# First score maxima in the drain, the second sequence's front in the last tile's step and the drain, value matmuls ahead of the probabilities in steps with a maximum

## What was changed

The second sequence's front moves from the drain's end and the first `max` steps to the last tile's step (`stat`) and the drain (`apply`, `pre`, `qk`, `split`, `load`); the first `max` step is in the last tile's step, and the drain holds the next five at other places. The first sequence's `pre`, `qk`, `split` and `load` come up to a tile earlier, and `sums` moves to the drain. The fronts of the third and fourth sequence are placed anew in `early` and `late`. The second stacked keys and the second normalised input get other memory, with the waits to match. In `probs` steps that still have a `max` behind them, `values1` is issued ahead of the probabilities' matmuls. The weight chunks are issued at other steps, in another order.

```diff
--- before.py
+++ after.py
@@ -155,7 +155,7 @@
 
         half_st = H1 * SEQ // 2
         qst = [stack(region_a, 0), stack(region_b, half_st), stack(region_r, 0), stack(region_b, 0)]
-        kst = [stack(region_a, 2 * HP * KZW), stack(region_b, 3 * half_st), stack(region_r, half_st), stack(region_b, 2 * half_st)]
+        kst = [stack(region_a, 2 * HP * KZW), stack(region_a, HP * KZW), stack(region_r, half_st), stack(region_b, 2 * half_st)]
         pt = [region_r[:, 4096 + i * 2048:4096 + (i + 1) * 2048].rearrange("p (h t) -> p h t", h=4) for i in range(2)]
 
         def parts_at(region, at):
@@ -163,7 +163,7 @@
 
         qk_parts = [parts_at(region_r, 6656)] + [parts_at(region_b, 4 * half_st)] * (BATCH - 1)
         wv_raw, bv_raw = region_r[:, 2048:3072], region_r[:, 3072:4096]
-        z1, xn1 = y[0], hT[0]
+        z1, xn1 = y[0], [hT[0], region_r[:, 0:SEQ], hT[0], hT[0]]
         qk_late = [pts[0][:, i * 4:(i + 1) * 4, :].rearrange("p h q -> p (h q)") for i in range(2)]
         qk_f = [[rot_b[:, i * SEQ:(i + 1) * SEQ] for i in range(2)]] + [qk_late] * (BATCH - 1)
         v1 = [pts[1][:, :, :].rearrange("p h q -> p (h q)").rearrange("p (t h g) -> p t h g", t=NT, h=H1),
@@ -272,10 +272,9 @@
 
 
             n = BATCH * 16
-            early = {6: (("qk", 1),), 7: (("val", 1),), 8: (("split", 1),), 9: (("stat", 2),), 10: (("load", 1),),
-                     11: (("apply", 2),), 12: (("pre", 2),), 14: (("qk", 2),), 15: (("val", 2),), 16: (("split", 2),),
-                     17: (("load", 2), ("stat", 3)), 19: (("apply", 3),), 21: (("pre", 3),)}
-            late = {2: (("qk", 3),), 4: (("split", 3),), 6: (("load", 3),), 17: (("val", 3),), 50: (("rstat", 0),), 52: (("rapply", 0), ("rstat", 1)),
+            early = {7: (("val", 1),), 8: (("stat", 2),), 10: (("apply", 2),), 14: (("pre", 2),), 16: (("qk", 2),),
+                     17: (("val", 2),), 18: (("split", 2),), 20: (("load", 2),)}
+            late = {1: (("stat", 3),), 3: (("apply", 3),), 6: (("pre", 3),), 8: (("qk", 3),), 9: (("split", 3),), 13: (("load", 3),), 17: (("val", 3),), 50: (("rstat", 0),), 52: (("rapply", 0), ("rstat", 1)),
                     53: (("rpre", 0),), 54: (("rapply", 1), ("rstat", 2)), 55: (("rpre", 1), ("route", 0)),
                     57: (("rapply", 2), ("route", 1)), 58: (("rpre", 2), ("scale", 0)),
                     60: (("route", 2), ("scale", 1)), 62: (("scale", 2),)}
@@ -343,7 +342,9 @@
                 yield from early.get(i, ())
                 if t == 0:
                     yield from of(BLOCKS, ("y_att", k))
-                yield from l1({27: "stat", 28: "apply", 31: "sums"}.get(i))
+                yield from l1({27: "stat", 28: "apply"}.get(i))
+                if i == NTILES - 1:
+                    yield from l1("stat", b=1)
                 if t == 1:
                     yield from of(BLOCKS, ("ff_stats", k))
                 yield from of(NTILES, ("vals", i), ("heads", i + 1), ("masks", i + 1))
@@ -354,7 +355,7 @@
                 if t == 3:
                     yield from of(BLOCKS, ("stream", k + 3))
                 yield from fronts.get(i, ())
-                yield from l1({29: "pre", 30: "wv"}.get(i))
+                yield from l1(*{28: ("pre",), 29: ("split", "load"), 30: ("wv",)}.get(i, ()))
                 yield from of(NTILES, ("rotsum", i + 2))
                 if t == 1:
                     yield from of(BLOCKS, ("ff_rstd", k))
@@ -370,42 +371,45 @@
                 yield from of(NTILES, ("oT", i), ("qk", i + 4))
                 if i == NTILES - 1:
                     yield "up", HC * k + 1
+                    yield from l1("max")
                 yield "wo", i
                 if t == 1:
                     yield from of(BLOCKS, ("ff_apply", k))
-                if i == 29:
+                if i == 28:
                     yield from l1("qk")
-                if i == 30:
-                    yield from l1("split", "load")
                 yield from of(NTILES, ("rot", i + 3))
             b, m = BLOCKS - 1, HC * BLOCKS
-            yield from (("y_att", b), ("shift", b), ("ff_stats", b), ("ff_rstd", b), ("up", m - 4), ("ff_apply", b),
-                        ("hnT", b))
             yield from l1("zero")
             yield from l1("zero", b=1)
-            yield from l1("max")
+            yield from l1("apply", b=1)
+            yield "y_att", b
+            yield from l1("pre", b=1)
+            yield "shift", b
+            yield from l1("max", i=1)
+            yield from (("ff_stats", b), ("ff_rstd", b), ("up", m - 4))
+            yield from l1("qk", b=1)
+            yield "ff_apply", b
+            yield from l1("sums")
+            yield "hnT", b
+            yield from l1("split", b=1)
             yield "down", b - 1
-            yield from l1("max", i=1)
-            yield "base", b
-            yield "up", m - 3
+            yield from l1("max", i=2)
+            yield from (("base", b), ("up", m - 3))
             yield from l1("val")
-            yield from l1("max", i=2)
+            yield from l1("max", i=3)
             yield "up", m - 2
-            yield from l1("stat", b=1)
-            yield from l1("max", i=3)
+            yield from l1("load", b=1)
+            yield from l1("max", i=4)
             yield from (("up", m - 1), ("to_exp", m - 1))
-            yield from l1("apply", b=1)
-            yield from l1("max", i=4)
+            yield from l1("max", i=5)
             yield "down", b
-            yield from l1("pre", b=1)
-            yield from l1("max", i=5)
 
         ln_no, ln_applied = {}, []
         stats_of = {"fapply": "fstat", "napply": "nstat", "ff_apply": "ff_stats", "apply": "stat", "rapply": "rstat"}
         for what, n in layer_steps():
             if what == "l1":
                 what, n, i = n
-                l1_bank[what, n, i] = {"pre": 2, "qk": 0}.get(what, 4) if n == 0 else 4
+                l1_bank[what, n, i] = {"pre": 2, "qk": 6 if n else 0}.get(what, 4)
             if what in ("fstat", "nstat", "ff_stats", "stat"):
                 ln_no[what, n] = len(ln_no)
             if what in ("fapply", "napply", "ff_apply", "apply"):
@@ -484,8 +488,8 @@
                     sp.dma_start(v_off[p][0:WIN, t], v_al[p][WIN:P, t - 1]).then_inc(v_off_in[t], 16)
                 sp.dma_start(v_off[p][WIN:P, t], v_al[p][0:WIN, t]).then_inc(v_off_in[t], 16)
 
-            gu_chunks = [("gu", 2 * c) for c in (2, 3, 7, 8, 9, 10, 11, 0, 1, 4, 5, 6, 12, 13, 14, 15)]
-            chunks = gu_chunks[:14] + [("down", 8 * c) for c in range(4)] + gu_chunks[14:]
+            order = (7, 8, 9, 10, 11, 12, 13, 0, 1, 5, 6, None, 2, 3, 4, None, None, None, 14, 15)
+            chunks = [("down", 8 * order[:n].count(None)) if c is None else ("gu", 2 * c) for n, c in enumerate(order)]
 
             def l1(what, b, i):
                 g = 16 * b + i
@@ -493,10 +497,10 @@
                     sp.wait_ge(S["rotated"], NTILES)
                     sp.dma_start(wv_raw, A["wv"]).then_inc(T["wv_in"], 16)
                     sp.dma_start(bv_raw, A["bv"].partition_broadcast(P)).then_inc(T["wv_in"], 16)
-                if what == "probs" and g % 3 == 1 and chunks:
+                if what == "probs" and g % 16 in (0, 2, 4, 6, 12, 14) and chunks:
 
                     kind, e0 = chunks.pop(0)
-                    sp.wait_ge(T["ex"], g)
+                    need(sp, T["ex"], g)
                     if (kind, e0) == ("gu", 28):
                         sp.wait_ge(T["pv"], 8 * (BATCH - 1))
                         sp.wait_ge(T["v_sb"], BATCH)
@@ -518,8 +522,10 @@
                         sp.dma_start(parts_dram[z, :, :, :].rearrange("r p t -> p r t"), qk_parts[b][z]).then_inc(T["stored"], 16)
                 if what == "load":
                     sp.wait_ge(T["stored"], 32 * (b + 1))
-                    if b == 0:
-                        sp.wait_ge(S["o_mm"], NTILES - NT)
+                    if b < 2:
+                        sp.wait_ge(S["o_mm"], NTILES - (0 if b else NT))
+                    if b == 2:
+                        sp.wait_ge(T["v_mm"], b)
                     for row, at_q, at_k, n in RUNS:
                         for z, (st, at) in enumerate(((qst, at_q), (kst, at_k))):
                             sp.dma_start(st[b][row * DK:(row + n) * DK, :, :],
@@ -806,9 +812,9 @@
                         a.wait_ge(T["w_in"], 5 * 16)
                         a.wait_ge(T["q_bias"], 1)
                     a.wait_ge(T["xn_mm"], b + 1)
-                    if b:
-                        a.wait_ge(T["v_mm"], b)
-                    act_(xn1[:, :], bank(l1_bank[what, b, i]), ACT.Identity, scale=gb1[:, 0:1], bias=gb1[:, 1:2])\
+                    if b > 1:
+                        a.wait_ge(T["v_mm"], 2 * b - 3)
+                    act_(xn1[b][:, :], bank(l1_bank[what, b, i]), ACT.Identity, scale=gb1[:, 0:1], bias=gb1[:, 1:2])\
                         .then_inc(T["xn_sb"], 1)
                 if what == "qk":
                     if b == 1:
```

(11 more changed lines are left out.)

## The computation

```python
x = x + _L0_attn_ref(_layernorm(x), ...)
x = x + _L0_ffn_ref(_layernorm(x), ...)      # 2 layers x 4 sequences = 8 blocks; 4 tiles of 128 tokens each
x = x + _L1_attn_ref(_layernorm(x), ...)     # the attention below
x = x + _L1_ffn_ref(_layernorm(x), ...)      # shared expert + 32 routed experts

def _L1_attn_ref(x, Wq, bq, Wk, bk, Wv, bv, gamma, beta):    # H = 8 heads, dk = 16, S = 512
    ...                                                      # xn = layer norm of x
    q = (xn @ Wq + bq).reshape(B, S, H, dk).transpose(0, 2, 1, 3)
    k = (xn @ Wk + bk).reshape(B, S, H, dk).transpose(0, 2, 1, 3)
    v = (xn @ Wv + bv).reshape(B, S, H, D).transpose(0, 2, 1, 3)
    ...                                                      # scores = q k / sqrt(dk)
    p = jax.nn.softmax(scores, axis=-1)
    att = jnp.einsum('bhst,bhtd->bhsd', p, v)
    out = att.reshape(S, B, D, H).sum(axis=-1).reshape(B, S, D)
    return out
```

## The kernel as it stood

| what | before |
|---|---|
| the profiled execution's own time | 735.15 us |
| span of its trace | 733.3 us |
| TensorE (PE) busy | 610.7 us, 83% |
| VectorE (DVE) busy | 528.1 us, 72% |
| ScalarE (ACT) busy | 368.6 us, 50% |
| GpSimd (POOL) busy | 314.8 us, 43% |
| granted TensorE clock, mean | 0.943 of full speed |
| maxima, L1175 on DVE | 64 of 1219 ns, 76.2 us; DVE idle before them 35.9 us |
| exponentials, L842 on ACT | 64 of 1027 ns, 64.5 us; ACT idle before them 35.2 us |
| granted clock 440-460, 460-480, 480-500, 500-520 us | 1.00, 0.74, 0.75, 0.93 |

### Its profile

How to read it: one execution, slowest core, us unless ns; L and a number is a source line. 1 busy time by engine, 2 the same in 40 slices (tenths; PEclk the granted TensorE clock), 3 DMA queues, 4 the chain that set the end, 5 groups by cost and what they waited for, 6 DMA issues and landing times. The chain is left out here.

```text
span 733.3 us, 14244 instructions
## 1 busy us (share of the span) xinstructions
PE 610.7 (83%) x5188; PEld 357.7 (49%) x5189; DVE 528.1 (72%) x979; ACT 368.6 (50%) x598; POOL 314.8 (43%) x286
## 2 busy tenths in 40 slices
PE   3767787999999999999998867588889887669991
PEld 3335555667667676676765644222323344424540
DVE  5768878898887988879897457677577365637772
ACT  0223332675765757657575513246465772036760
POOL 2764546546455464555672333321000010636772
PEclk9878999999999999999999999869999999889996
DMA  8231010101011010010101240678332610112224
GB/s 267 55 102 52 16 31 9 30 16 24 17 23 31 16 24 16 23 31 16 24 23 66 63 67 6 129 160 204 99 115 88 257 63 0 33 50 61 70 62 133
DMA packets 31872, 47.15 MB, mean 64 GB/s; under 512 B 5520, under 2 KB 21948, under 8 KB 30524
## 3 DMA queue, kind: packets, MB, share of 16 engines
q1 hardware_dynamic: 30268, 43.09, 22.3%
q0 software_dynamic: 1536, 3.16, 1.3%
HBM read 29.12 MB, written 9.46 MB: 53 GB/s over the span
## 5 line engine op out<-in xcount | busy, mean ns | idle before, releaser
L612 POOL TENSOR_TENSOR rnorm<-ssum_c,neg_half 128x16 f32<-128x16 f32 x32 | 94.4, 2951 | 109.0 <-DVE ssum_c L1015 107.3
L1175 DVE TENSOR_REDUCE mneg<-ps 128x2 f32<-128x1024 f32 x64 | 76.2, 1219 | 35.9 <-PE ps L1620 35.7
L624 POOL TENSOR_TENSOR region_r<-region_b,region_d 128x512 f32<-128x512 f32 x64 | 82.8, 1316 | 38.9 <-DVE region_b L1020 38.4
L842 ACT ACTIVATE region_r<-ps 128x1024 f32<-128x1024 f32 x64 | 64.5, 1027 | 35.2 <-PE ps L1633 35.2
L590 POOL TENSOR_TENSOR var_eps<-mv,eps 128x4 f32<-128x4 f32 x20 | 8.0, 402 | 145.3 <-DVE mv L957 145.3
L744 ACT ACTIVATE region_a<-ps 128x1024 f32<-128x1024 f32 x32 | 32.8, 1025 | 64.4 <-PE ps L1405 64.4
L1404 PE MATMUL ps<-region_d,hT 128*128 128x512 f32 x64 | 38.4, 686 | 20.6 <-DVE region_b L1020 19.7
L729 ACT ACT_TABLE_LOAD x39 | 50.0, 1283 | 1.4 <-PEq L1869 0.7
L1020 DVE TENSOR_TENSOR region_b<-ps,rnorm 128x1024 f32<-128x1024 f32 x32 | 39.1, 1222 | 11.9 <-POOL rnorm L612 11.1
L1518 PE MATMUL ps<-region_a,region_d 128*114 128x512 f32 x96 | 45.6, 597 | 0.3 <-ACT region_a L761 0.3
L1490 PEld LDWEIGHTS ps<-region_d,oT 128*128 128x128 f32 x256 | 34.9, 199 | 19.3 <-issue 12.7
(11 more groups left out here) (225 smaller groups left out, 1401.4 us busy)
## 6 DMA issues: line engine op xcount, KB each, us to landing
region_a<-in_wgu SPq DMA_DIRECT2D x16, 512.0 KB, 3.5
region_b<-region_a SPq DMA_DIRECT2D x56, 130.0 KB, 2.3
region_d<-in_wd SPq DMA_DIRECT2D x4, 1024.0 KB, 6.8
parts_dram<-region_b SPq DMA_DIRECT2D x6, 384.0 KB, 2.7
xs_dram<-region_a SPq DMA_DIRECT2D x1, 2064.0 KB, 7.9
pts<-xs_dram SPq DMA_DIRECT2D x32, 64.5 KB, 1.8
region_d<-in_wqkv SPq DMA_DIRECT2D x2, 768.0 KB, 8.3
region_b<-parts_dram SPq DMA_DIRECT2D x4, 384.0 KB, 5.7
```

Of the source, the lines that this page charges most:

```text
L612: g.tensor_tensor(rnorm[:, :], ssum_c[n % 2][:, :], neg_half[:, :], ALU.pow).then_inc(S["rnormed"], 1)
L624: g.tensor_tensor(dst, src, tab, ALU.mult).then_inc(S["rot_bb"], 1)
L842: act_(dst, bank(l1_bank[what, b, i], of=2), ACT.Exp).then_inc(T["ex"], 1)
L1175: d.tensor_reduce(mneg[b % 2][:, 2 * i:2 * i + 2], bank(l1_bank[what, b, i], of=2) .rearrange("p (q t) -> p q t", q=2), AX.X, ALU.max, neg ...
```

## On the chip

Change in run time: -1.4%.

The changed kernel took 724.69 us (median of 4 runs, 722.07 to 727.92) against 735.2 us before (733.92 to 735.79): a ratio of 0.9858, with a 95% interval of 0.9822 to 0.9894. That is 10.5 us less, where 13.5 were forecast (722 us). A second timing gave 723.21 against 734.87 us, 11.7 us less. All ratios are of executions in the fast state; two of the ten executions of Experiment 4's kernel (742.66 and 744.11 us) were in the slow one, and the median of the other eight is 736.4 us.

A forecast was written before the change was run, and what follows sets the result against it. VectorE's maxima bound the stage before the first probabilities; then TensorE, two bank sets and both readers interlock. Filling waits gives -8 -5.5 -2 +2 = -13.5 us, so 722 us, between 714 and 730.

The forecast's parts named there:

- The main cause: Drain to first probabilities: the second sequence's front runs earlier, in the drain's own gaps, winning 8 us.
- sixteen maxima (19.5 us): After the drain's end near 451 us: VectorE's maxima plus about 4.5 us other work, first probabilities near 475.5 us.
- a wait of 3.94 us: Before the first probabilities: TensorE stands still 3.94 us for the second sequence's normalised tile, since its front starts late.
- 1 us back for the fuller drain: In the drain: the work added there costs about 1 us.
- the order of the value matmuls: Steps with probabilities and maxima: values ahead remove a 0.45 us wait; pair 3.46 to 3.1 us, 5 to 6 us won.
- The new wait: In each pair of steps: the even maximum waits for the odd probabilities' bank until their exponential ends, 0.35 us.
- The shift's rows: Around the second shift: no weight chunk issued there, so TensorE's 2.59 us wait for its rows shrinks, 2 us won.
- the 1 us that the fourth sequence's front was to cost back: Among the probabilities: the fourth sequence's front, moved there, costs about 1 us.
- The routed experts' part: Behind the change: the routed experts keep their length.
- The rival of a drain longer by 8 us: Drain: early front and maxima queue ahead of the last feed-forward, then low clock and key stalls; 738 us, slower 0.04.

The follow-up runs named there:

- Experiment 4: The changed kernel with the second sequence's projections, split, store and load moved out of the drain again, statistics and normalisation staying early: 737.09 us, ratio 1.0029 to the kernel before.

## Afterwards

### Why the prediction was right, and which term was off

**The main cause** was said rightly: the second sequence's keys come in time. In the kernel before, their statistics, projections, store and load came only late in the drain and behind it. From the projections (452.49 us) to the first matmuls on the loaded keys (474.00 us) it took 21.5 us; at its end TensorE stood still 2.95 us until the keys were back from DRAM, and VectorE had gaps of up to 2.61 us. Now the drain covers that chain: the last load is issued at 444.94 us and lands 9.2 us later, well before its first use at 465.13 us, and the first probabilities follow the drain after 23.4 us instead of 32.7. The proof is its removal: with only the projections, the store and the load of that front moved behind the drain again, TensorE waited 6.65 us for the keys, the first probabilities followed the drain after 31.2 us, and the kernel took 736.4 us against 736.7 before on the same chip. So 7.8 of the 9.3 us won in this stretch go with the keys; the rest goes with work that moved to other stretches.

**How near the forecast came here was in part luck.** It had the first probabilities at 475.5 us; they came at 475.35. But this trace reached the last tile 1.2 us earlier than the one before the change (417.1 against 418.3 us), and a second trace has 476.4. The forecast filled the stretch behind the drain with sixteen maxima (19.5 us) and 4.5 us of other VectorE work, 24.0 in all. In the trace VectorE finished only fourteen there, and the 2.72 us that it waited at 471.20 us, for a score tile behind the third sequence's projections, stood in no term; the two errors nearly cancel. The forecast also put a wait of 3.94 us at 463.69 us down to the second sequence's normalised tile. That tile's transposes ran at 450.15 us; the wait was for the third sequence's, at a time when VectorE was busy, so there was nothing to win from it. TensorE's timeline before the change, then VectorE's of the changed kernel:

```profile
450.15 0.60 PE L1599 MATMUL ps<-ident,y 128*128 128x128 f32 x4
...
452.49 1.02 PE L1605 MATMUL ps<-hT,region_a 128*128 128x512 f32 x2
```

```profile
471.20 1.23 DVE L1181 TENSOR_REDUCE mneg<-ps 128x2 f32<-128x1024 f32 x1 [2.72 <-PE ps L1626]
```

**The drain.** The forecast had 8 us for the keys and 1 us back for the fuller drain, 7 together. The trace has 9.3 won and 2.2 back, 7.1 together. The drain's part is uncertain: four kernels with the new drain took 34.8 to 34.9 us for it, two with the old one 32.7 and 34.3. TensorE's timelines, before and after, and then with the projections, the store and the load moved out of the drain, show what happens in it:

```profile
430.80 0.66 PE L1509 MATMUL ps<-ident,region_b 128*128 128x128 f32 x4 [3.78 <-DVE region_b L964]
431.30 0.60 PE L1620 MATMUL ps<-region_a 96*128 96x512 bf16 x2
431.73 4.47 PE L1527 MATMUL ps<-region_d,region_b 114*128 114x128 f32 x24
```

```profile
424.68 0.63 PE L1605 MATMUL ps<-ident,y 128*128 128x128 f32 x4 [2.48 <-DVE y L970]
...
432.87 1.10 PE L1611 MATMUL ps<-region_r,region_a 128*128 128x512 f32 x2 [1.77 <-DVE region_b L1078]
433.81 1.02 PE L1612 MATMUL ps<-region_r,region_a 128*128 128x512 f32 x2
434.66 0.60 PE L1515 MATMUL ps<-ident,region_b 128*128 128x128 f32 x4
435.10 2.84 PE L1533 MATMUL ps<-region_d,region_b 114*128 114x128 f32 x24
```

```profile
435.24 1.12 PE L1512 MATMUL ps<-ident,region_b 128*128 128x128 f32 x4 [2.80 <-DVE region_b L967]
436.15 5.33 PE L1530 MATMUL ps<-region_d,region_b 114*128 114x128 f32 x24
```

The last feed-forward's transposes (the rows of `ident,region_b`) begin 12.5 us after the start of the drain in the kernel before and 17.6 us after it in the changed kernel. Most of that is paid for the second sequence's normalisation and transposes, which now go ahead (TensorE waits 2.48 us for the tile), not for its projections: with these moved out it is still 16.8 us. More than half of it comes back, and part of that by the clock. The group of 24 matmuls took 2.84 us at a granted clock of 1.00 (434 to 438 us), 4.47 us before, where the clock was 0.73 and 0.84 (430 to 434 and 434 to 438 us), and 5.33 us with the projections moved out, at 0.50 (436 to 440 us). So the projections also keep TensorE at work ahead of that group; without them the drain took 37.1 us. This is read from the traces and was not tried alone.

**The term that was too large** is the order of the value matmuls: 5.5 us were forecast, 2.6 measured (the stretch with maxima took 82.1 us with the old order and 79.5 with the new one, all else as changed). The mechanism was right: the wait for a maximum goes, a wait for an exponential comes. But the pair was put at 3.1 us and took 3.26. The new wait was 0.40 us where 0.35 was forecast, and the step from a score tile's matmuls to the values' takes 0.54 us (503.30 to 503.84), not 0.44, which the sum had left out. Beside it, the `end` steps, which close a sequence's attention, got a wait that no term held: their selector matmuls (L1671) now wait for ScalarE's copy, which stands behind one more exponential. From the first of them to the next group it takes 2.74 us (509.06 to 511.80), 1.99 before (521.46 to 523.45), and two such steps lie in this stretch. An estimate from these rows, 21 pairs at 0.20 us less two `end` steps at 0.75 us, gives 2.7 us.

```profile
509.06 1.13 PE L1671 MATMUL ps<-sel,oT 128*64 128x34 f32 x32
510.74 1.13 PE L1671 MATMUL ps<-sel,oT 128*64 128x34 f32 x32 [0.56 <-ACT oT L854]
511.80 1.16 PE L1617 MATMUL ps<-region_a,hT 128*128 128x128 f32 x8
```

**The shift's rows**: 2 us were forecast for no chunk (a load of the experts' weights) being issued near the second shift. The 2.59 us wait did go, but the chunk's step was the wrong reason: with chunks in every third step again, one right ahead of the shift, the probabilities came 0.23 us late and the kernel lost nothing (723.35 us). The traces point to the fourth sequence's load, ahead of the shift in the queue before and behind it now; that was not tried alone. This term and the 1 us that the fourth sequence's front was to cost back were 1 us of gain together. With the old order of the values and all else as changed, the stretch with maxima took 82.1 us instead of 84.2, so together they gave 2.1. The two gains also depend on each other: with the values first and nothing else, the kernel took 734.39 us (0.9978 of before), because what it won was spent in a longer wait (3.45 us) for these rows.

**The sum.** Where the change acts, the trace has +2.2 -9.3 -4.7 = -11.8 us (drain, to the first probabilities, to the last maximum); the two timings gave -10.5 and -11.7. The forecast had -13.5 for the same parts: -7 up to the first probabilities (-7.1 in the trace), -5.5 for the values (-2.6) and -1 for the shift and the fourth front (-2.1). The routed experts' part kept its length (132.8 against 132.7 us), as forecast. The rival of a drain longer by 8 us did not come. The low clock it named did: 0.50 between 460 and 468 us. It could not be won back cheaply: with extra matmuls holding the clock at 1.00, VectorE's wait at the third sequence's projections shrank from 2.54 to 0.73 us, but these matmuls stretched the pace of a maximum to 1.33 us, and no time was gained (725.3 against 723.21 us). What the low clock costs by itself is not shown.

### What to carry to other kernels

Where stages of a pipeline follow each other, look for the chain with the longest latency that the next stage needs (here projections, split, store to DRAM, load back: from 452.5 to 474.0 us) and start it inside the stage before, even if that stage then ends a little later. Try such a move by taking it alone out of the finished change, since gains that share a wait do not add up. When reordering matmuls around shared PSUM banks, write the pair's cycle down with both readers, from start to start: VectorE's wait of 0.61 us went (531.90 to 532.95 us, at a pace of 0.44) and ScalarE's of 0.40 us came, so 0.20 us of a pair stayed.

### What the runs showed of the hardware

In these runs a small DMA landed later the more loads were issued just before it. The 8 KB rows of a shift landed 2.4 us after their issue with only a store of two times 384 KB 1.5 us ahead, 4.0 with that store and one 512 KB chunk right ahead, and 8.0 with a load of six DMAs and two chunks ahead. The Trainium skill says in "DMA: Bandwidth & Descriptors", section "Queues, rings and completion order", that each DMA engine consumes the descriptors of a ring in ring order; these landing times agree with that.

TensorE's granted clock fell to 0.50 (1.2 GHz; 460 to 468 us) in the stretch where score tiles at VectorE's pace left it idle between groups, and stayed at 1.00 (2.4 GHz) when four more matmuls filled each gap. The Trainium skill says in "TensorE: Matmul & The Clock Gate", section "Part 1: The HAM clock gate", that the throttled state is the default and that activity releases it; the traces agree. Where VectorE sets the pace, filling the gaps gained nothing (725.3 against 723.21 us); in the drain, where a group of 24 matmuls is waited for, it took 2.84 us at 1.00 and 5.33 us at 0.50.

Totals spread more than the stages do. In eight traces the time up to the drain lay between 416.4 and 419.7 us and the time behind the last exponential between 131.0 and 134.8 us, with nearly the same instructions, while the stretch with maxima agreed within 0.1 us among the four traces that have the new order of the values in the changed kernel and no extra matmuls (79.4 to 79.5 us).
